# A different load order, fewer semaphore signals, and GpSimd's row scatters tied to steps of the other engines

## The diff under test

SyncE issues the first chunks of x and the weights before anything that has to wait; the weights get eight staging buffers of their own (row buffers 2 and 3, the Gelu output, and two more) in place of two that are reused; the high parts are written to a new tile and to the weight slots of the second stage. The stores of the split weights, the clearing of the first rows and the copies of the biases come later, between the loads of chunks 4 to 12. ScalarE's queue issues the small inputs. ScalarE splits two high parts in each of turns 1 to 4, GpSimd all low parts ahead of its scatters. GpSimd's third to eighth scatter of a chunk each wait for a semaphore that VectorE or ScalarE raises in the same turn. VectorE raises a semaphore only behind the last of a group of instructions and takes the loop products four by four; Gelu raises one signal for a unit in place of four.

```diff
@@ -243,7 +238,7 @@
         skip = sb("skip", [P, UNITS, BLK])
 
         w_in = sb("w_in", [P, 2, 2, H])
-        w_split = sb("w_split_s", [P, 2, 2, 2, H], F32R)
+        w_up = sb("w_up", [P, E // 2, 2, H], F32R)
...
@@ -262,6 +257,17 @@
         y_t = sb("y_t", [P, 2, TILE])
 
 
+        assert FC * TILE == 2 * H and WR == 2 and G * ROW >= 4 * H
+        w_raw = []
+        for held in (row[:, 2], row[:, 3]):
+            w_raw += [held.rearrange("p g k -> p (g k)")[:, 2 * H * k:2 * H * (k + 1)] for k in range(2)]
+        w_raw += [act_f[:, k].rearrange("p c m -> p (c m)") for k in range(2)]
+        w_raw = [held.rearrange("p (e h) -> p e h", e=2) for held in w_raw] + [w_in[:, k] for k in range(2)]
+        w_hi = [w_up[:, k] for k in range(E // 2)] + [held[:, k] for held in (w1_t, w2_t) for k in range(WR)]
+
+        zero = ends_rep[:].rearrange("p i k t -> p (i k t)")[:, 0:ROW]
+
+
         ps_t = bank[:, 0:2, :].rearrange("p k (g m) -> p k g m", g=4)
...
+        s_adjin = sem("adj_loaded")
         s_bias = sem("biases_stored")
         s_blank = sem("first_rows_of_regions_cleared")
         s_adjt = sem("adj_transposed")
+        s_adjc = sem("adj_transposed_copied")
         s_adj = sem("adj_matrices_ready")
...
-            sp.dma_start(gate_b[:, 0:1], bias_gate).then_inc(s_small, 16)
-            sp.dma_start(gate_b[:, 1:2], out_bias_gate).then_inc(s_small, 16)
-            sp.dma_start(wg_s[:], Wg).then_inc(s_small, 16)
-            sp.dma_start(bg_s[:], bg.partition_broadcast(P)).then_inc(s_small, 16)
-            for k in range(1, UA):
-                load_x(Turn(0, k, UA, CHUNKS))
-
-            def w_source(k):
+            def load_w(k):
                 layer, e = k // (E // 2), 2 * (k % (E // 2))
                 if layer == 0:
-                    return W1[e:e + 2].rearrange("e p h -> p e h")
-                return W2[e:e + 2].rearrange("e (c p) d -> p e c d", p=P)
-
-            def load_w(k):
-                if k >= 2:
-                    sp.wait_ge(s_wlo, k - 1)
-                dst = w_in[:, k % 2]
-                if k >= E // 2:
-                    dst = dst.rearrange("p e (c d) -> p e c d", c=FC)
-                src = w_source(k)
-                for e in range(2):
-                    sp.dma_start(dst[:, e], src[:, e]).then_inc(s_wl[k % 2], 16)
-
-            def store_w(k):
+                    sp.dma_start(w_raw[k], W1[e:e + 2].rearrange("e p h -> p e h")).then_inc(s_wl[k], 16)
+                else:
+                    for i in range(2):
+                        sp.dma_start(w_raw[k][:, i].rearrange("p (c d) -> p c d", c=FC),
+                                     W2[e + i].rearrange("(c p) d -> p c d", p=P)).then_inc(s_wl[k], 16)
+
+            def split_at(k):
                 layer, e = k // (E // 2), 2 * (k % (E // 2))
+                return w_dram[e:e + 2, layer].rearrange("e p h -> p e h")
+
+            def store_hi(k):
+                sp.wait_ge(s_whi, k + 1)
+                sp.dma_start(split_at(k)[:, :, 0:H], w_hi[k].bitcast(F32)).then_inc(s_ws, 16)
+
+            def store_lo(k):
                 sp.wait_ge(s_wlo, k + 1)
-                dst = w_dram[e:e + 2, layer].rearrange("e p h -> p e h")
-                sp.dma_start(dst, w_split[:, k % 2].bitcast(F32).rearrange("p e k h -> p e (k h)")).then_inc(s_ws[k % 2], 16)
-
-            load_w(0)
-            load_w(1)
-
-            sp.wait_ge(s_const, N_CONST)
-            for c in range(2 * (E - 1)):
-                sp.dma_start(rows[c * TOKENS:c * TOKENS + TILE].rearrange("(p j) k -> p (j k)", j=BLK),
-                             got[:, 0].rearrange("p j k -> p (j k)")).then_inc(s_blank, 16)
+                sp.dma_start(split_at(k)[:, :, H:2 * H], w_raw[k]).then_inc(s_wlo_out if k < 4 else s_ws, 16)
+
+            def chunk_of(k):
+                return Turn(k // UA, k % UA, UA, CHUNKS)
+
+            def clear(first, until):
+
+                for c in range(first, until):
+                    sp.dma_start(rows[c * TOKENS:c * TOKENS + TILE].rearrange("(p j) k -> p j k", j=BLK),
+                                 zero.unsqueeze(1).to_broadcast([P, BLK, ROW])).then_inc(s_blank, 16)
+
+            def biases(first, until):
+                with nc.allow_non_contiguous_dma(reason="biases, once"):
+                    for e in range(first, until):
+                        sp.dma_start(b_dram[e, :, 0:FC], b1[e].rearrange("(c p) -> p c", p=P)).then_inc(s_bias, 16)
+
+            load_x(chunk_of(0))
+            sp.dma_start(adj_s[:], adj).then_inc(s_adjin, 16)
+            load_x(chunk_of(1))
+            for k in range(2):
+                load_w(k)
+            load_x(chunk_of(2))
+            for k in range(2, 4):
+                load_w(k)
+            load_x(chunk_of(3))
+            for k in range(4, E):
+                load_w(k)
+
+            load_x(chunk_of(4))
+            for k in range(4):
+                store_lo(k)
+            load_x(chunk_of(5))
+            clear(0, 7)
+            load_x(chunk_of(6))
+            clear(7, 2 * (E - 1))
+            load_x(chunk_of(7))
+            for k in range(4):
+                store_hi(k)
+            load_x(chunk_of(8))
+            for k in range(4, E):
+                store_lo(k)
+            load_x(chunk_of(9))
+            for k in range(4, E):
+                store_hi(k)
+            load_x(chunk_of(10))
+            biases(0, E // 2)
+            load_x(chunk_of(11))
+            biases(E // 2, E)
             with nc.allow_non_contiguous_dma(reason="biases, once"):
-                for e in range(E):
-                    sp.dma_start(b_dram[e, :, 0:FC], b1[e].rearrange("(c p) -> p c", p=P)).then_inc(s_bias, 16)
                 sp.dma_start(b_dram[:, :, FC], b2).then_inc(s_bias, 16)
-            for k in range(E):
-                store_w(k)
-                if k + 2 < E:
-                    load_w(k + 2)
-                load_x(Turn(1 + k // UA, k % UA, UA, CHUNKS))
-            for k in range(UA + E, CHUNKS):
-                load_x(Turn(k // UA, k % UA, UA, CHUNKS))
-
-            for i in range(2):
-                sp.wait_ge(s_ws[i], 16 * E // 2)
+            for k in range(12, CHUNKS):
+                load_x(chunk_of(k))
+
+            sp.wait_ge(s_ws, 16 * (2 * E - 4))
+            sp.wait_ge(s_wlo_out, 16 * 4)
             sp.wait_ge(s_bias, 16 * (E + 1))
 
@@ -577,29 +604,31 @@
                 if t.real:
                     wait_apart(pool, s_const, s_slot, 1, t, 1)
                     r = t.slot(4)
+
+                    steps = {}
+                    if t.on(4).real:
+                        steps = {2: (s_x1, 1, t.on(3), 1), 3: (s_h2, 2, t.on(2), 1), 4: (s_h2, 2, t.on(2), 2),
+                                 5: (s_tin, 2, t.on(4), 1), 6: (s_norms, 1, t.on(6), 1), 7: (s_tout, 2, t.on(4), 1)}
                     for b in range(G):
+                        if b in steps:
+                            wait_turn(pool, *steps[b])
                         pool.indirect_dma_start(out=rows, out_offset=bass.IndirectOffsetOnAxis(ap=slot_low[:, r, b:b + 1], axis=0),
                                                 in_=row[:, r, b, :], in_offset=None, bounds_check=NROWS - 1,
                                                 oob_is_err=False).then_inc(s_row[r], 16)
 
             def split_lo(k):
                 pool.wait_ge(s_whi, k + 1)
-                if k >= 2:
-                    pool.wait_ge(s_ws[k % 2], 16 * (k // 2))
                 for e in range(2):
-                    last = pool.tensor_tensor(w_split[:, k % 2, e, 1], w_in[:, k % 2, e],
-                                              w_split[:, k % 2, e, 0].bitcast(F32), ALU.subtract)
+                    last = pool.tensor_tensor(w_raw[k][:, e].bitcast(F32R), w_raw[k][:, e], w_hi[k][:, e].bitcast(F32), ALU.subtract)
                 last.then_inc(s_wlo, 1)
 
-            def turn(t):
-                scatter_rows(t.back(LAG))
-                for k in weight_steps(t):
-                    split_lo(k)
+            for k in range(E):
+                split_lo(k)
 
             pool.sem_inc(s_landed, 1)
             pool.wait_ge(s_blank, 16 * 2 * (E - 1))
-            for k in range(TURNS):
-                turn(Turn(k // UA, k % UA, UA, CHUNKS))
+            for k in range(CHUNKS):
+                scatter_rows(Turn(k // UA, k % UA, UA, CHUNKS))
 
             def landed(t):
                 g = t.slot(GR)
...
@@ -635,16 +664,25 @@
 
         @block.scalar
         def _(act):
+            for k, edges in enumerate((edge_bias, out_edge_bias)):
+                act.dma_start(eb[:, k, :], edges).then_inc(s_small, 16)
+            for k, w in enumerate((gate_weight, out_gate_weight, loop_gate)):
+                act.dma_start(gate_w[:, k:k + 1], w).then_inc(s_small, 16)
+            for k, shift_by in enumerate((bias_gate, out_bias_gate)):
+                act.dma_start(gate_b[:, k:k + 1], shift_by).then_inc(s_small, 16)
+            act.dma_start(wg_s[:], Wg).then_inc(s_small, 16)
```

(143 more changed lines are left out.)

## What the kernel has to compute

```python
h = layernorm(x)                                     # (128, 128, 128)
msg = (A_in @ h + edge_bias) * sigmoid(h @ gate_weight + bias_gate) \
    + (A_out @ h + out_edge_bias) * sigmoid(h @ out_gate_weight + out_bias_gate) \
    + h * sigmoid(h @ loop_gate)
x = x + relu(msg)
xf = layernorm(x).reshape(-1, 128)
top_w, top_i = top_k(xf @ Wg + bg, 2)                # 8 experts
w = softmax(top_w)
out = sum over the token's two experts e: w[e] * (gelu(xf @ W1[e] + b1[e]) @ W2[e] + b2[e])   # hidden 512
return x + out
```

## Baseline

| what | value |
| --- | --- |
| time, median of 3 runs | 778.59 us (778.43 to 781.35) |
| the profiled execution | 774.0 us, span 772.2 us |
| PE busy | 690.5 us (89%) |
| DVE busy | 621.8 us (81%) |
| ACT busy | 516.4 us (67%) |
| POOL busy | 522.4 us (68%) |
| turns of the first stage: rows of the first chunk placed, of the last | 85.1 us, 282.0 us |
| granted clock, 85 to 282 us and 310 to 772 us | 0.77, 0.99 of full speed |

### Its profile

How to read it: one execution, slowest core, us unless ns; L and a number is a source line. 1 busy time by engine, 2 the same in 40 slices (tenths; PEclk the granted TensorE clock), 3 DMA queues, 4 the chain that set the end, 5 groups by cost and what they waited for, 6 DMA issues and landing times.

```text
span 772.2 us, 19004 instructions
## 1 busy us (share of the span) xinstructions
PE 690.5 (89%) x5004; PEld 625.6 (81%) x5004; DVE 621.8 (81%) x2129; ACT 516.4 (67%) x1389; POOL 522.4 (68%) x460
## 2 busy tenths in 40 slices
PE   3929899999999629999999999999999999999991
PEld 2616767677766529999999899998999999999991
DVE  6638999988989767888788788887888888888881
ACT  3719887887787416766676677776677777777770
POOL 1302587656746776667788788786888878888883
PEclk9967977977979559999999999999999999999996
DMA  8686554523522246587866957449755443544310
GB/s 244 124 153 221 181 185 149 192 100 106 206 103 91 98 157 186 178 247 234 280 177 199 302 165 211 139 158 313 269 165 146 127 122 96 153 125 125 98 44 14
DMA packets 96432, 127.07 MB, mean 165 GB/s; under 512 B 37303, under 2 KB 58176, under 8 KB 96336
## 3 DMA queue, kind: packets, MB, share of 16 engines
q1 hardware_dynamic: 78992, 83.56, 39.3%
q0 software_dynamic: 17344, 42.51, 15.0%
HBM read 71.41 MB, written 56.99 MB: 166 GB/s over the span
## 4 chain that ended last, share of the span: by engine, by line
PE 50%; DMA 3%; issue 1%; POOL 1%; SPq 0%; POOLq 0%; DVE 0%
PE bank L1231 7%; PE bank L1233 7%; PE bank L1232 7%; PE bank L1245 7%; PE bank L1246 7%; PE bank L1250 7%; DMA w_t<-w_split 3%; PE bank L1259 3%; PE bank L1221 3%; POOL out_dram L621 1%; POOLq L156 0%; SPq L455 0%; SPq L439 0%; DVE row L1109 0%; SPq L449 0%
## 5 line engine op out<-in xcount | busy, mean ns | idle before, releaser
L732 ACT ACTIVATE act_f<-bank,b_t 128x256 f32<-128x256 f32 x560 | 219.9, 476 | 43.6 <-PE bank L1233 40.8
L624 POOL DMA_INDIRECT rows<-row,to_row x140 | 177.4, 1267 | 58.2 <-issue 33.3
L621 POOL DMA_INDIRECT out_dram<-row,to_row x140 | 182.2, 1301 | 47.5 <-issue 37.8
L581 POOL DMA_INDIRECT rows<-row,slot_low x128 | 137.4, 1073 | 67.6 <-issue 34.7
L1097 DVE TENSOR_TENSOR act_lo<-act_f,act_hi 128x1024 fp32r<-128x1024 f32 x140 | 170.3, 1216 | 0.1
L1231 PE MATMUL bank<-in_hi,w_t 128*128 128x256 f32 x560 | 158.6, 283 | 4.1 <-DMA w_t<-w_split 3.9
L1233 PE MATMUL bank<-in_hi,w_t 128*128 128x256 f32 x560 | 157.5, 281 | 0.0
L1232 PE MATMUL bank<-in_lo,w_t 128*128 128x256 f32 x560 | 157.0, 280 | 0.0
L1245 PE MATMUL bank<-act_hi,w_t 128*128 128x256 f32 x560 | 149.6, 301 | 2.3 <-DMA w_t<-w_split 2.3
L1246 PE MATMUL bank<-act_hi,w_t 128*128 128x256 f32 x560 | 137.5, 280 | 0.0
L739 ACT ACTIVATE y_t<-bank,b_t 128x256 f32<-128x256 f32 x140 | 66.6, 476 | 100.2 <-PE bank L1250 100.2
(11 more groups left out here) (169 smaller groups left out, 1290.1 us busy)
## 6 DMA issues: line engine op xcount, KB each, us to landing
row<-rows SPq DMA_DIRECT2D x140, 260.0 KB, 3.4
w_t<-w_split SPq DMA_DIRECT2D x40, 512.0 KB, 5.5
xs<-in_x_dram SPq DMA_DIRECT2D x16, 512.0 KB, 4.0
w_split<-w_split_s SPq DMA_DIRECT2D x8, 1024.0 KB, 6.6
w_in<-in_L_ffn_W_dram SPq DMA_DIRECT2D x16, 256.0 KB, 7.0
rows<-row SPq DMA_DIRECT2D x14, 260.0 KB, 6.8
b_t<-biases SPq DMA_DIRECT2D x140, 2.5 KB
rows<-row,to_row POOLq DMA_INDIRECT x140
```

The lines of the kernel that those rows point to most:

```text
L581: pool.indirect_dma_start(out=rows, out_offset=bass.IndirectOffsetOnAxis(ap=slot_low[:, r, b:b + 1], axis=0), in_=row[:, r, b, :], in_offs ...
L621: pool.indirect_dma_start(out=out_rows, out_offset=at, in_=got[:, g, j, P:2 * P], in_offset=None, bounds_check=TOKENS - 1, oob_is_err=Fals ...
L624: pool.indirect_dma_start(out=rows, out_offset=at, in_=got[:, g, j, :], in_offset=None, bounds_check=NROWS - 1, oob_is_err=False).then_inc ...
L732: act.activation(act_f[:, s, c, :], ps_h[s][:, c, :], ACT.Gelu, bias=b_t[:, w, c:c + 1]).then_inc(s_act, 1)
```

## Timing with the edit

Slower: a run takes 0.77% more time than it did.

| | before | after |
| --- | --- | --- |
| median, 28 runs each | 777.78 us (772.97 to 783.21) | 784.93 us (778.34 to 792.58) |
| ratio, 95% interval | 1 | 1.0077 (1.0055 to 1.0099) |
| the profiled execution | 774.0 us, span 772.2 us | 787.66 us, span 785.8 us |

The change made the kernel slower by 0.77%, about 6 us, where 18.6 us less had been forecast. A ratio leaves out the executions that lie over 1.5% above the fastest of their kernel, so it differs somewhat from the quotient of the two medians.

The account below looks back on a forecast made before the run. VectorE was taken to fill the first stage's turns and TensorE to be the chain behind it, at about 300 us. Sum: 778.6 - 13 + 2 - 1.5 - 6 = 760 us, 8 times in 10 between 750 and 770.

Parts of the forecast that it names:

- The strongest way to the other side: First stage: late scatters, landings lengthened by bias copies, each paced turn 2 us longer, 24 us back, 790 us; slower: 0.03.
- The ties: First stage: waits of scatters for later steps should cost little; the eighth lands just ahead of the step needing its buffer.
- The gain in the middle: VectorE's turns: token copy freed from scatters, at most 0.65 us in 12 turns; 6 us counted, with the thinner signals.
- The start: Kernel start: about 13 us from VectorE's idle wait and about 1.5 us from small inputs, less 2 us for splits.
- the wait for chunk 4: Start: VectorE's 13.21 us idle until chunk 4 of x landed; loading x first removes about 13 us.
- earlier small inputs: Start: adjacency matrix and Sigmoid table come earlier, about 1.5 us gained.
- splits closer together: Start: GpSimd's splits beside VectorE still stretch some of its small operations, now closer together; 2 us given back.
- what the first stage saves reaches the end one for one: Behind the graph stage TensorE is the chain, hardly touched, so first-stage savings should reach the end in full.
- The thinner signals: Fewer semaphore signals, one for four of the Gelu; counted within the 6 us of the middle turns.

## Afterwards

### Why the prediction was wrong

**The main cause.** The change moved nine copies of the expert biases, made of single four-byte elements, from the start of the kernel into the steady turns behind chunks 10 and 11 of x. There they kept the 16 DMA engines busy (share 0.87 and 0.89, at 81 and 66 GB/s, beside 0.35 and 125 GB/s in later turns), the row scatters landed after up to 16.2 us (7.2 before), and the step of VectorE that writes a row buffer waited 6.66 and 11.91 us for them. Two turns took 48.0 us where they had taken 27.2. The time of the same kernel with the same copies at the same places, but as whole rows (which puts the biases in the wrong order), was 766.0 us, 0.984 of before, with 28.0 us for these turns; that is 18 us less than the change as it was made, and 15 us less than a repeat of that on the same chip (1.0039 of before). So about 12 of the 18.6 us that were forecast are there once the copies do no harm. With the copies put back into the start the time was 773.5 us, 0.996 of before, 6 us below that repeat.

**The term that was missing.** The prediction counted the leaving of the copies as 13 us gained in the start and had no price for them at their new place. Yet the trace of before held that price: VectorE had waited 13.21 us for data that stood behind them. The moved transfer took its cost along; what changed was who waited. The Trainium skill's page "DMA: Bandwidth & Descriptors", section "Rules for kernel authors", says that a non-contiguous last dimension becomes one descriptor per element and should be made contiguous. The trace agrees: 5,585 packets under 512 B around the copies (120 to 172 us), 554 around them as whole rows (120 to 152 us).

**The strongest way to the other side.** It was named as scatters that end late, made slower by the copies, with every paced turn 2 us longer and a time of 790 us. The cause was right and its chance of 3% far too low. The size per turn was wrong: only the turns with the copies grew, by 9.9 and 10.9 us, the seven behind them not at all (96.7 and 96.5 us). The sum was off too, since 24 us on the forecast 760 make 784 and not 790; that 784.9 was measured is luck.

**The ties.** They were judged to cost little, since the last scatter would land just ahead of the step that needs its buffer. In quiet turns that held: with the copies in the start, tied and untied kernels stood at 0.9962 and 0.9966 of before. Beside the late copies it did not: tied 1.0039, untied 0.9963 on the same chip, 5.9 us. The third scatter waits for the row write, the row write for the scatters of the chunk before, and the second group of copies is issued right behind the row write (145.19 and 146.87 us); so six of eight scatters leave beside the second group of copies, in one trace after GpSimd stood 6.41 us. Untied, four of eight left beside it in one trace and one in another. But the loss does not need the ties: with them the three turns from 9 to 12 took 60.5 and 56.2 us in two traces, without them 55.7 and 52.1, and 42.0 before the change. How often an untied execution escapes the second wait (10.12 us in one trace, 1.24 in the other), and whether that is all of the 5.9 us, stays open.

**The gain in the middle.** The prediction had 6 us from a token copy of VectorE at a mean of 844 ns, read as a collision with scatters in every turn. The mean, of nine copies from 98 to 216 us, hid two of 1.44 and 5.06 us; the other seven took 0.15 to 0.16 us, and one of 1.10 us lay ahead of them. Each of these three copies ended within 0.1 us of a weight split of GpSimd, as in the timelines of VectorE and GpSimd before the change:

```profile
112.35 5.06 DVE L795 COPY row<-token_of 128x8 int32<-128x8 int32 x1
...
112.42 4.95 POOL L590 TENSOR_TENSOR w_split_s<-w_in,w_split_s 128x512 fp32r<-128x512 f32 x4
```

This copy starts with the splits and ends with them. So spreading scatters had nothing to relieve; with the splits earlier, the three turns from 86 us on (6 to 9) fell from 45.5 to 43.5 us, and that was all. The Trainium skill, "SBUF — State Buffer", section "Who interferes with whom", has VectorE and GpSimd share a port pair; when VectorE works in a mode with two ports, as a copy can, whoever issues first holds the pair for its whole instruction and the other blocks. The pair of rows fits it in part: the copy was held, but for four splits in a row (4.95 us) and not for one. Scatters showed no such hold: a small operation of VectorE that took 1.19 us beside a split stayed at a mean of 152 ns from 98 to 216 us, where from 131 us on GpSimd was busy with scatters for 7.9 to 9.8 us of every turn.

**The start.** 12.5 us net were forecast (13 from the wait for chunk 4 and 1.5 from earlier small inputs, less 2 for splits closer together); the row write of turn 6 came 7.8 us sooner. The wait of 13.21 us did vanish, but the row write of turn 4 came only 10.6 us sooner: just ahead of it four of VectorE's loop products took 5.11 us beside a split of 5.10 us, where the same four took 1.14 us a turn later. The next two turns took 2.8 us longer (30.2 instead of 27.4 us). Nearly all of the gain came from the copies leaving: with them back in the start, the new load order was 0.7 us ahead at turn 6.

**What stays open.** The difference between 0.984 with whole rows and 0.996 with the copies in the start lies ahead of turn 18 in the traces: 8.3 us there (246.05 and 254.33), 7.6 us at the end. The prediction took it that what the first stage saves reaches the end one for one. In the traces the stretch behind the row write of turn 18 took 516.7 us before the change and 518.0 to 519.8 us in the seven with it, so 1.3 to 3.1 us did not; there is one trace of before, and the reason was not looked for. The thinner signals were not tried by themselves.

### What to carry to other kernels

When a change moves a transfer, price it at its new place by what waited for it at the old one, and look at which queue shares the DMA engines there; here small elements cost time of the DMA engines, not bytes. A pace that ties an engine's issues to steps which themselves wait for earlier issues was harmless here while landings were quick, and beside slow ones it held back issues that would otherwise have left in time. And before a mean duration is multiplied by a count, look at the single instructions: here two of nine held all of the excess.

### What the runs showed of the hardware

20 KB in four-byte elements cost 48 - 28 = 20 us in two turns, with the DMA engines at a share of 0.87 and 0.89 over 23.5 and 24.5 us, while the same 20 KB in whole rows made no wait that the trace shows; in a second trace of the same kernel the two turns took 43.7 us. The transfers that suffered were on another queue: the indirect scatters' landing had a median of 14.8 us between 153 and 178 us, and of 3.1 us over the whole stage with whole rows.
